# A decoder block on one core: q and k parts stacked within SBUF, first loads reordered, placing tables rewritten

### Which function is being tuned?

```python
# attention: 16 heads of 16, 4 groups of keys, window of 128
Q = (x @ Wq).reshape(B, T, KV_GROUPS, QG, D)
K = (x @ Wk).reshape(B, T, KV_GROUPS, D)
V = (x @ Wv).reshape(B, T, KV_GROUPS, D)
scores = jnp.einsum('btgqd,bsgd->bgqts', Q, K) / jnp.sqrt(jnp.float32(D))
p = jax.nn.softmax(jnp.where(allowed[None, None, None], scores, NEG_INF), axis=-1)
att = jnp.einsum('bgqts,bsgd->btgqd', p, V).reshape(B, T, M) @ Wo + bo
# scan: in_proj, causal conv of 4 taps, silu; then 256 steps over 16 states
dA = jnp.exp(d[..., None] * A)
state = state * dA + (d * u)[..., None] * b[:, None, :]
y = jnp.einsum('bdn,bn->bd', state, c)
# the block
x = x + attn(_layernorm(x))
x = x + scan(ctx_1024, gate=_layernorm(x))
x = x + ffn(_layernorm(x))   # linear_bit: rmsnorm, int8 rounding, ternary weights
```

### Which lines change?

- q and k parts go from SBUF straight to their stacked rows (stack_part), part 1 and 2 at the step qkd, part 3 at qks; the two DRAM tensors are gone. A copy of q is one transfer with 2 KB runs (two heads of 512 tokens); six for q and six for k in each half, as before.
- So that this needs no reordering, ScalarE first rewrites the columns of the q and k weights by channel and head (four copies).
- On SyncE's queue the in_proj and conv weights come first, then the context of batch 0, x of the first half, the rest of the context, the rest of x, and then masks and later weights; the small projection tables move to ScalarE's queue.
- 19 instead of 14 warm-up matmuls.
- All numbers of PLACE and LAG are other ones. In TensorE's order the convolutions of batches 1, 2 and 3 and the second half's q, k and v now stand before the first score matmuls; before, the second half's q, k and v stood behind them.

```diff
-WARM = 14
+WARM = 19
...
+STACK_LOADS = [16 * (Q_PARTS.count(i) + K_PARTS.count(i)) for i in range(3)]
...
-    "conv": ([-25.242, -2.733, 1.056, 2.019], 0),
-    "xproj": ([-14.725, 2.739, 4.989, 9.913], 0),
-    "xT": ([-12.537, -0.468], 0),
-    "dt": ([-12.386, 2.696, 5.465, 10.207], 0),
-    "qkv": ([-5.238, 3.72], 0),
-    "smax": ([2.042, 5.17, 10.311, 13.684], 0.581),
...
+    "conv": ([-82.796, -26.685, -2.556, -1.047], 0.0),
+    "xproj": ([-59.061, -4.979, 5.295, 5.642], 0.0),
+    "xT": ([-25.273, 3.015], 0.0),
+    "dt": ([-38.923, -1.922, 5.098, 10.417], 0.0),
+    "qkv": ([-21.797, -0.258], 0.0),
+    "smax": ([2.706, 4.994, 10.782, 13.799], 0.506),
...
-SCAN_LAG = {"diag": -2.946, "dbu": -0.585, "decays": -0.932, "scan": 0, "cmul": 0.689, "sum": 1.886}
+SCAN_LAG = {"diag": -4.362, "dbu": -0.385, "decays": -0.48, "scan": 0.0, "cmul": 0.19, "sum": 2.163}
...
-        q_dram = nc.dram_tensor("q_parts_dram", (3, D, NT * P), BF16).ap()
-        k_dram = nc.dram_tensor("k_parts_dram", (3, GROUPS * DH, NT * P), BF16).ap()
...
+        wqkv_rows = fb[:, 0:KD * 384].rearrange("p (k c) -> p k c", k=KD)
...
-            sp.dma_start(ctx_pad[:, :, TAPS - 1:], ctxT.rearrange("p (b l) -> p b l", b=BATCH)).then_inc(ld_ctx, 16)
-            sp.dma_start(ip_sb, ipT).then_inc(ld_ctx, 16)
-            sp.dma_start(cw_sb.rearrange("p k d -> p (k d)"), convw.to_broadcast([P, TAPS * D])).then_inc(ld_ctx, 16)
+            ctx_rows = ctxT.rearrange("p (b l) -> p b l", b=BATCH)
             xv = x.rearrange("(t p) d -> p t d", p=P)
-            for h in range(2):
-                sp.dma_start(x_sb[:, 4 * h:4 * h + 4, :], xv[:, 4 * h:4 * h + 4, :]).then_inc(ld_x[h], 16)
-            sp.dma_start(ch[:, :], chan).then_inc(ld_proj, 16)
-            sp.dma_start(xp_sb[:, :, :], xpT).then_inc(ld_proj, 16)
-            sp.dma_start(dtw_sb[2 * STATE:, :], dtT).then_inc(ld_proj, 16)
+            sp.dma_start(ip_sb, ipT).then_inc(ld_cw, 16)
+            sp.dma_start(cw_sb.rearrange("p k d -> p (k d)"), convw.to_broadcast([P, TAPS * D])).then_inc(ld_cw, 16)
+            sp.dma_start(ctx_pad[:, 0:1, TAPS - 1:], ctx_rows[:, 0:1, :]).then_inc(ld_ctx[0], 16)
+            sp.dma_start(x_sb[:, 0:4, :], xv[:, 0:4, :]).then_inc(ld_x[0], 16)
+            sp.dma_start(ctx_pad[:, 1:, TAPS - 1:], ctx_rows[:, 1:, :]).then_inc(ld_ctx[1], 16)
+            sp.dma_start(x_sb[:, 4:8, :], xv[:, 4:8, :]).then_inc(ld_x[1], 16)
+            sp.dma_start(msk[:, :, :], maskb).then_inc(ld_g, 16)
+            sp.dma_start(wo_sb[:, :, :], wo).then_inc(ld_g, 16)
+            sp.dma_start(bo_sb[:, :], bo.to_broadcast([P, D])).then_inc(ld_g, 16)
+            sp.dma_start(g12_sb[:, :, :].rearrange("p k d -> p (k d)"), g12.to_broadcast([P, 2 * D])).then_inc(ld_g, 16)
+            sp.dma_start(g3_sb[:, :], g3.to_broadcast([P, HID])).then_inc(ld_g, 16)
             weights = (w1T, w2T, w3T)
 
             def load_c(n):
@@ -389,22 +395,27 @@
                              .to_broadcast([P, 1, UNITS, SEQ]))\
                   .then_inc(c_ld[n % C_SLOTS], 16)
 
+            def stack_part(hf, i):
+
+                cols = slice(hf * BANK, (hf + 1) * BANK)
+                for s in range(len(Q_PARTS)):
+                    if Q_PARTS[s] == i:
+                        sp.dma_start(q_st[hf][DH * s:DH * (s + 1), :, :].rearrange("d (h m) t -> d h (m t)", m=2),
+                                     q_parts[i][:, :, :].rearrange("p m t -> p (m t)")).then_inc(stacked[i], 16)
+                    if K_PARTS[s] == i:
+                        sp.dma_start(k_st[DH * s:DH * (s + 1), :, cols],
+                                     k_parts[i]).then_inc(stacked[i], 16)
+
             for step in order_of("sp"):
                 kind, *a = step
                 if kind == "qkd":
 
-                    hc = slice(a[0] * BANK, (a[0] + 1) * BANK)
-                    for i, ready in enumerate((q1_ok, q2_ok, q3_ok)):
+                    for i, ready in enumerate((q1_ok, q2_ok)):
                         sp.wait_ge(ready, 3 * (a[0] + 1))
-                        sp.dma_start(q_dram[i, :, hc].rearrange("(m p) t -> p m t", m=2), q_parts[i][:, :, :]).then_inc(scr_w, 16)
-                        sp.dma_start(k_dram[i, :, hc], k_parts[i]).then_inc(scr_w, 16)
+                        stack_part(a[0], i)
                 if kind == "qks":
-                    hc = slice(a[0] * BANK, (a[0] + 1) * BANK)
-                    sp.wait_ge(scr_w, 16 * 6 * (a[0] + 1))
-                    for s in range(len(Q_PARTS)):
-                        rows = slice(DH * s, DH * (s + 1))
-                        sp.dma_start(q_st[a[0]][rows, :, :], q_dram[Q_PARTS[s], :, hc].rearrange("(h d) t -> d h t", d=DH)).then_inc(st_ok, 16)
-                        sp.dma_start(k_st[rows, :, hc], k_dram[K_PARTS[s], :, hc].rearrange("(g d) t -> d g t", d=DH)).then_inc(st_ok, 16)
+                    sp.wait_ge(q3_ok, 3 * (a[0] + 1))
+                    stack_part(a[0], 2)
...
             act.dma_start(id_f[:, :], identf).then_inc(ld_misc, 16)
-            act.dma_start(wqkv_sb[:, :, :], wqkv).then_inc(ld_qkv, 16)
-            act.dma_start(msk[:, :, :], maskb).then_inc(ld_g, 16)
+            act.dma_start(ch[:, :], chan).then_inc(ld_proj, 16)
+            act.dma_start(xp_sb[:, :, :], xpT).then_inc(ld_proj, 16)
+            act.dma_start(dtw_sb[2 * STATE:, :], dtT).then_inc(ld_proj, 16)
+            act.dma_start(wqkv_rows, wqkv).then_inc(ld_qkv, 16)
             act.dma_start(k_st[STACK:STACK + 3, :, :].rearrange("p g t -> p (g t)"), onesb.to_broadcast([3, GROUPS * NT * P])).then_inc(kones, 16)
-            act.dma_start(wo_sb[:, :, :], wo).then_inc(ld_g, 16)
-            act.dma_start(bo_sb[:, :], bo.to_broadcast([P, D])).then_inc(ld_g, 16)
-            act.dma_start(g12_sb[:, :, :].rearrange("p k d -> p (k d)"), g12.to_broadcast([P, 2 * D])).then_inc(ld_g, 16)
-            act.dma_start(g3_sb[:, :], g3.to_broadcast([P, HID])).then_inc(ld_g, 16)
 
 
             act.wait_ge(hneg, 1)
             s.activation(act_warm[:, :], round_sb[:, 0:1], ACT.Silu).then_inc(act_chain, 1)
             chain[0] += 1
+
+            act.wait_ge(ld_qkv, 16)
+            for k in range(KD):
+                s.activation(wqkv_sb[:, k, 0:D].rearrange("p (m d h) -> p m d h", m=2, d=DH),
+                             wqkv_rows[:, k, 0:D].rearrange("p (h m d) -> p m d h", m=2, d=DH), ACT.Copy).then_inc(wqkv_ok, 1)
+            s.activation(wqkv_sb[:, :, D:320].rearrange("p k (d g) -> p k d g", d=DH),
+                         wqkv_rows[:, :, D:320].rearrange("p k (g d) -> p k d g", d=DH), ACT.Copy).then_inc(wqkv_ok, 1)
+            s.activation(wqkv_sb[:, :, 320:384], wqkv_rows[:, :, 320:384], ACT.Copy).then_inc(wqkv_ok, 1)
...
-                    dve.wait_ge(ld_ctx, 48)
+                    dve.wait_ge(ld_cw, 32)
...
+                    if a[0] <= 1:
+                        pe.wait_ge(ld_ctx[a[0]], 16)
...
-                    pe.wait_ge(ld_qkv, 16)
+                    pe.wait_ge(wqkv_ok, KD + 2)
...
-                        pe.wait_ge(st_ok, 16 * 12 * (b // 2 + 1))
+                        for i in range(3):
+                            pe.wait_ge(stacked[i], STACK_LOADS[i] * (b // HALF + 1))
```

More of the change, by code:

```diff
@@ L74 @@
 PLACE = {
-    "conv": ([-25.242, -2.733, 1.056, 2.019], 0),
-    "ln1": ([-18.15, 3.154], 0),
-    "ln1x": ([-18.696, -0.531], 0),
-    "xproj": ([-14.725, 2.739, 4.989, 9.913], 0),
-    "xT": ([-12.537, -0.468], 0),
-    "dt": ([-12.386, 2.696, 5.465, 10.207], 0),
-    "qkv": ([-5.238, 3.72], 0),
[L82 to L94, removed]
-    "smax": ([2.042, 5.17, 10.311, 13.684], 0.581),
-    "msplit": ([4.856, 8.383, 12.484, 17.145], 0),
-    "maxT": ([4.391, 8.955, 12.929, 17.468], 0),
-    "mrow": ([3.506, 10.2, 12.344, 18.195], 0),
@@ L99 @@
[L99 to L117, removed]
@@ L118 @@
-    "ffE": ([21.522, 21.945, 26.729, 27.162, 34.224, 36.002, 46.08, 81.548], 0),
-    "aneg": ([-21.518], 0),
+    "conv": ([-82.796, -26.685, -2.556, -1.047], 0.0),
+    "ln1": ([-55.877, -39.048], 0.0),
+    "ln1x": ([-33.672, -24.475], 0.0),
+    "xproj": ([-59.061, -4.979, 5.295, 5.642], 0.0),
+    "xT": ([-25.273, 3.015], 0.0),
+    "dt": ([-38.923, -1.922, 5.098, 10.417], 0.0),
+    "qkv": ([-21.797, -0.258], 0.0),
+    "qk2": ([-13.748, -3.377], 0.0),
+    "qkd": ([-17.989, -1.216], 0.0),
@@ new lines @@
+    "qks": ([-13.729, 2.121], 0.0),
+    "dtw": ([-4.61, -0.553, 1.232, 6.442], 0.0),
+    "dtl": ([-34.814, 3.265, 5.155, 14.894], 0.0),
+    "dtu": ([-26.56, 4.503, 8.368, 14.374], 0.0),
+    "dT": ([-2.663, 7.003, 14.609, 18.762], 0.0),
+    "xb": ([-28.877, -12.411, -7.586, 14.381], 0.0),
+    "wld": ([-27.597, 1.543, 5.109], 0.0),
+    "wsum": ([-3.346, 9.849, 13.574], 0.0),
+    "wq": ([-2.025, 8.478, 13.014], 0.02),
+    "alpha": ([16.983], 0.0),
+    "alpha2": ([18.707], 0.0),
+    "smax": ([2.706, 4.994, 10.782, 13.799], 0.506),
@@ new lines @@
+    "msplit": ([4.691, 8.363, 12.539, 17.07], 0.0),
+    "maxT": ([4.28, 8.467, 12.177, 17.107], 0.0),
```

(52 more changed lines are left out.)

### Where does the old version spend its time?

The page is one execution under the profiler, slowest core; times in us unless marked ns, Lnnn a source line. Parts: engine busy times, 40 slices in busy tenths (PEclk is TensorE's granted clock), DMA queues, the critical chain, the costliest instruction groups (busy, mean ns, idle before and its releaser), DMA issues.

```text
span 296.1 us, 4476 instructions
## 1 busy us (share of the span) xinstructions
PE 253.2 (86%) x1486; PEld 182.3 (62%) x1490; DVE 215.9 (73%) x397; ACT 201.1 (68%) x366; POOL 167.7 (57%) x185
## 2 busy tenths in 40 slices
PE   7589787499999999898999998898899959875645
PEld 7465675286677775576587765476748847574223
DVE  0235559258669883998899779789848897897980
ACT  2057799045485798579807996899589578936861
POOL 2020839307784982495819821969399668981420
PEclk9699999699999999999999999999999999979975
DMA  6906799706016999230301011101130203000001
GB/s 231 326 3 130 255 123 107 108 2 215 0 35 216 130 119 165 57 127 1 92 25 57 16 51 28 57 15 35 55 79 13 72 1 101 8 0 18 20 0 37
DMA packets 20425, 23.16 MB, mean 78 GB/s; under 512 B 1895, under 2 KB 19375, under 8 KB 20015
## 3 DMA queue, kind: packets, MB, share of 16 engines
q1 hardware_dynamic: 19388, 21.05, 32.5%
q10 hardware_dynamic: 1014, 1.83, 1.7%
HBM read 19.69 MB, written 3.18 MB: 77 GB/s over the span
## 4 chain that ended last, share of the span: by engine, by line
PE 61%; ACT 17%; DVE 10%; issue 8%; DMA 2%; SPq 0%; DVEq 0%; ACTq 0%
PE ring L1004 35%; PE d_bu L1004 15%; PE y_acc L1042 6%; ACT q_part L754 3%; ACT d_a L591 3%; ACT pt L689 3%; DVE s_t L902 2%; DMA pt<-in_convw 2%; PE ring L1237 2%; ACT q_half L748 1%; DVE ff_hmax L981 1%; ACT L591 1%; ACT L666 1%; DVE q_half L970 1%; DVE q_half L975 1%
## 5 line engine op out<-in xcount | busy, mean ns | idle before, releaser
L502 POOL TENSOR_TENSOR s_t<-s_t,c_sb 128x512 f32<-128x512 f32 x64 | 80.8, 1285 | 32.4 <-DVE s_t L902 32.3
L902 DVE TENSOR_TENSOR_SCAN s_t<-d_a,d_bu 128x512 f32<-128x512 f32 x64 | 74.3, 1204 | 7.5 <-ACT d_a L591 4.4
L1004 PE MATMUL d_bu<-diag,dtuT 128*128 128x256 f32 x256 | 61.7, 382 | 3.5 <-DVE s_t L902 2.9
L591 ACT ACTIVATE d_a<-dt_sb,a_neg 128x255 f32<-128x255 f32 x128 | 54.2, 505 | 0.1
L1004 PEld LDWEIGHTS d_bu<-diag,dtuT 128*128 128x128 f32 x256 | 46.5, 190 | 11.8 <-DVE s_t L902 4.0
L1004 PE MATMUL ring<-msk 128*128 128x512 bf16 x96 | 37.2, 387 | 8.2 <-issue 6.7
L866 DVE TENSOR_REDUCE m_neg<-ring 128x2 f32<-128x512 f32 (+1 forms) x48 | 30.1, 681 | 13.1 <-PE ring L1004 13.1
L1042 PE MATMUL y_acc<-id_f,s_t 128*128 128x128 f32 x256 | 34.9, 282 | 0.0
L1042 PEld LDWEIGHTS y_acc<-id_f,s_t 128*128 128x128 f32 x256 | 30.9, 147 | 4.1 <-issue 1.2
L689 ACT ACTIVATE pt<-ring 128x512 f32<-128x512 f32 x48 | 25.1, 602 | 7.8 <-PE ring L1004 7.7
L492 POOL TENSOR_SCALAR_AFFINE_SELECT diag<-bT 128x512 f32<-128x512 f32 x32 | 20.6, 647 | 3.2 <-ACT bT L636 3.2
(11 more groups left out here) (158 smaller groups left out, 456.1 us busy)
## 6 DMA issues: line engine op xcount, KB each, us to landing
c_sb<-c_dram SPq DMA_DIRECT2D x32, 256.0 KB, 3.9
q_half<-q_parts_dram SPq DMA_DIRECT2D x12, 256.0 KB, 10.1
q_parts_dram<-q_part SPq DMA_DIRECT2D x6, 256.0 KB, 3.9
x_sb<-in_x SPq DMA_DIRECT2D x2, 512.0 KB, 11.5
wtmp<-in_w1T SPq DMA_DIRECT2D x1, 1024.0 KB, 5.4
wtmp<-in_w2T SPq DMA_DIRECT2D x1, 1024.0 KB, 4.8
wtmp<-in_w3T SPq DMA_DIRECT2D x1, 1024.0 KB, 7.1
out_dram<-x SPq DMA_DIRECT2D x8, 128.0 KB, 1.7
```

The costliest lines, as they stand in the source:

```text
L502: g.tensor_tensor(s_t[:, i % STATE_SLOTS, :], s_t[:, i % STATE_SLOTS, :], c_sb[:, n % C_SLOTS, :], ALU.mult).then_inc(cm_ok, 1)
L591: s.activation(d_a[:, i % 4, j * SEQ + 1:(j + 1) * SEQ], dt_sb[:, k, b * SEQ + 1:(b + 1) * SEQ], ACT.Exp, scale=a_neg[:, k * STATE + row + ...
L902: v.tensor_tensor_scan(s_t[:, i % STATE_SLOTS, :], d_a[:, i % 4, :], d_bu[:, i % DBU_SLOTS, :], 0.0, ALU.mult, ALU.add).then_inc(scan_ok, 1)
L1004: return nc.tensor.matmul(o, w, m, start=first, stop=last)
```

### How fast was the old version?

| quantity | value |
|---|---|
| time, median of 3 runs | 298.92 us (298.22 to 299.02) |
| the profiled execution's own time | 298.04 us |
| its span in the trace | 296.1 us |
| TensorE busy | 253.2 us (86%) |
| VectorE busy | 215.9 us (73%) |
| ScalarE busy | 201.1 us (68%) |
| GpSimd busy | 167.7 us (57%) |
| DMA | 23.16 MB, 20425 packets |
| mean granted TensorE clock | 0.953 |

### Did it help?

Change in run time: -8.2%.

| quantity | before | after |
|---|---|---|
| time, median of 4 runs | 298.57 us (298.05 to 299.02) | 274.04 us (273.69 to 274.30) |
| ratio | | 0.9178 (95% interval 0.9157 to 0.9199) |
| span of the profiled execution | 296.1 us | 272.3 us |
| TensorE busy | 253.2 us (86%) | 248.1 us (91%) |
| VectorE busy | 215.9 us (73%) | 212.0 us (78%) |

What follows compares the result with a forecast made beforehand. TensorE was taken as the bound. 6.5 us for the stack's stop, 1 to 2 us for earlier weights and up to 2.8 us for warm-up made 9 to 11 us; less 2 to 3 us, about 290.5 us, range 285.0 to 296.0.

Steps and rivals of the forecast that it cites:

- The clock: First convolution, 6.26 us where a later one takes 3.46: five more warm-up matmuls bridging the wait bring up to 2.8 us.
- the stop at the stack: TensorE's 6.48 us idle ahead of the first score matmul, while q and k parts travel through DRAM: 6.5 us saved.
- the start: Up to the first convolution: conv weights loaded ahead of the context save 1 to 2 us, more warm-up matmuls up to 2.8.
- TensorE sets the pace: TensorE, busy 152.55 of 160 us from 60 to 220 us, is the bound; time lost earlier returns nearly whole.
- the rewritten order tables: New engine order: second half's q, k and v fill the wait for the stack; tail from 260 us has no certain gain.
- The loss: 2 to 3 us taken off for later VectorE scans, four weight copies ahead of ScalarE's work, and the reordered tail.
- The way to the other side: Work ahead of the first scans delays their chain by more than TensorE wins, ending about 303 us; chance of slower 0.08.

### Why was the prediction wrong?

Forecast were 290.5 us in a range from 285.0 to 296.0; measured were 274.04, against 298.57 before. The direction was right, the forecast gain about a third of the measured one. The main cause of the outcome is the new order in the tables: put into the unchanged kernel alone it took the time from 298.17 to 283.4 us, 15 of the 24.5 us, and with the old order put back alone the changed kernel took 286.4 us. With the parts of q and k sent through DRAM again the changed kernel took 283.8 us, with the old first loads and 14 warm-up matmuls 279.1 us. These three losses, 12.4, 9.8 and 5.0 us, add up to more than the gain. The clock has some part in that, as told below; that the changes also shorten the same waits is likely but was not measured.

The forecast added up 6.5 us for the stop at the stack and 1 to 2 us and up to 2.8 us for the start, 9 to 11 us, and took off 2 to 3 us; 290.5 us is near the favourable end of what that leaves. With everything but the tables changed, the kernel gained 11.8 us (298.17 to 286.4). So what the sum did count came out near its size in total, and what it lacked were the 12.4 us of the tables.

- That TensorE sets the pace, and that time which it stands still less comes back at the end: right. Its standing still fell by 18.7 us and its busy time by 5.0 us, together the 23.8 us between the spans. The Trainium skill, Perfetto Trace Analysis, section Optimization Strategies, gives the aim of keeping that engine as busy as possible; the traces agree, with TensorE busy for 86% of the span before and 91% after.
- The start, put at 6.5 us for the stop at the stack, 1 to 2 us for the earlier first convolution: right in kind, too small. TensorE's standing still ahead of the first score fell by 12.6 us, from 15.48 to 2.92. The stop of 6.48 us went. A second one of 2.09 us, ahead of the first weight sum at 38 us, went too and had not been counted; with everything but the tables changed it was still there, so it is the order that removed it. The first convolution starts 2.8 us earlier, with no stop ahead of it where 3.96 us had been.
- The clock, put at up to 2.8 us for the first convolution: 2.6 us measured (6.26 to 3.62). The sum counted the clock only there, but it was low at the stop at the stack as well. Before, the granted clock is 0.50 from 54 to 58 us and 0.72 from 58 to 62 us, at the end of that stop and right behind it; after it is 1.00 in both. TensorE's busy time fell by 5.0 us in all, with 1.3 us of more warm-up in it.
- The step that failed: the rewritten order tables, for which the sum had no gain. They stood in it only as filler for the stop, and then as a loss, "a chain of short dependent steps, is reordered with no certain gain", for which, with later scans and the weight copies, 2 to 3 us were taken off. Measured is a gain of 7.4 us between the first score and the last scan (13.69 to 6.33 us of standing still). That the tables alone make it is shown: with the new order behind the first score TensorE stood still there for 6.0 to 7.5 us in every kernel run, whatever the loads, the way of the parts and the early order, and with the old order for 13.7 to 17.6 us (14.0 of the 17.6 without a seam of old and new order). The stretch from 60 to 220 us, busy for 152.55 of 160 us, had been taken as full; but its 7.45 us, and some 6 us more up to the last scan, were single waits of 0.2 to 2.3 us for steps of other engines, and the new order removed about half of that time. One such wait, of 2.27 us, was for a scan that stood behind a maximum of the feed-forward on VectorE; the new order has the maximum behind the scan. In all, TensorE's standing still fell by 18.7 us; with the new tables alone in the unchanged kernel it fell by 12.2 us.
- The loss: the stretch behind the last scan grew by 2.0 us (32.1 to 34.1), 1.2 us of it standing still. The four weight copies cost some 0.4 us: the first matmul behind the first convolution waited for 1.42 us, and without the copies for 1.04. Together that is about the size taken off, and far too small to matter.
- The way to the other side, the scan chain delayed by the work put ahead of it, to about 303 us, a figure with no sum behind it: the first scan did come later, at 44.4 instead of 40.2 us, and yet the last one ended at 238.2 instead of 263.9 us. The 4 us at the start were more than made up for on the way. Of the work named there the convolutions had been ahead of the first score before, too.

The Trainium skill, DMA: Bandwidth & Descriptors, section Rules for kernel authors, advises to issue a transfer early, compute, and wait late. The traces agree: with the parts still going through DRAM, but the second half's q, k and v in front of the wait, the stop fell from 6.48 to 2.09 us.

What stays open is the clock's exact share. In kernels that keep an early stop, the mean clock and the time differ from run to run (0.943 to 0.966 and 280.79 to 284.71 us with the parts sent through DRAM again), while the changed kernel's four runs lie within 0.6 us at 0.975 to 0.976. That those stops cause it was not tested by itself, and two things speak against a simple rule. With the new tables alone a stop of 2.09 us was followed by a clock of 1.00, where one of 2.04 us, in the changed kernel with the parts sent through DRAM, was followed by 0.57. And in a kernel with the changed kernel's order up to the first score the clock fell to 0.50 from 16 to 20 us, where the changed kernel has 1.00. So the losses of 5 to 16 us in the kernels with one thing put back hold some clock that the edit need not have caused; the time that TensorE stands still is the safer measure, and the tables lead in it as well.

### What carries over to other kernels?

Where one engine is busy for 95% of a long stretch, list its remaining waits before calling the stretch full: many short ones with different releasers can be a matter of order, and here a new order took half of their time without any instruction getting faster. A change's order tables deserve their own term in the sum, by the waits that they could remove on each side of the place where the rest of the change acts. A stop of a matmul engine can cost more than its length: look at the granted clock behind it, and in more than one execution, since it did not fall behind every stop.

### What did the runs show of the hardware?

- A stop of only 2.04 us was followed by slower matmuls: in the changed kernel with the parts sent through DRAM, a mask matmul behind it took 0.63 us and four us later 0.38 us, with a granted clock of 0.57 from 58 to 62 us, a mean over its two levels, 1.2 and 2.4 GHz. The Trainium skill, TensorE: Matmul & The Clock Gate, section "Part 1: The HAM clock gate", says that the clock depends on how busy the engine has been lately; these rows agree, and the next ones show that the length of one stop does not tell.
- A stop of the same length did not always do that: with the new tables alone TensorE stood still for 2.09 us ahead of the first score at 61.12 us, and the mask matmuls behind it took 0.38 us at a granted clock of 1.00. In the changed kernel it stood still for 1.42 us at 12.9 us, and the clock stayed at 1.00; with the parts sent through DRAM it stood still for 1.04 us at 13.1 us, and the clock was 0.72 from 17 to 23 us.
- A copy of a q part from SBUF to SBUF, 256 KB in runs of 2 KB, landed after 6.7 us in the median; the same copy back from DRAM in runs of 1 KB had taken 10.1 us, behind a store of 3.9 us. Both are as issued among the other transfers of their kernels; no run sets the place and the length of the runs apart.
